# LayerNorm on ScalarE, and a shared expert spread over the routing tail and the end of a local-attention and mixture-of-experts block

### What does this kernel compute?

```python
x = x + attention(layernorm(x))          # rotary embedding; each query sees itself and the 63 tokens before it
xf = layernorm(x).reshape(4096, 128)     # (xf - mean) / sqrt(var + 1e-5)
shared = silu(xf @ sg) * (xf @ su) @ sd  # 128 -> 256 -> 128, every token
xn = xf / max(norm(xf), 1e-12)
group_scores  = xn @ unit(group_centroids).T           # 8, top 4 kept
expert_scores = xn @ unit(expert_centroids).T + bias   # 32, others masked by -1e9
gates = softmax(top 4 of the masked expert_scores)
pos = place of the pair (token, choice) in its expert's list; dropped from 640 on
buf[expert, pos] = xf[token]
out_e = (silu(buf @ wg) * (buf @ wu)) @ wd             # for each of 32 experts
routed[token] += gate * out_e[expert, pos]
return x + shared + routed
```

### What was edited?

The statistics of the first norm are taken in six groups ahead of and in the first three f steps, not pair by pair; ScalarE applies both norms as Identity with a scale and a bias, and writes all four copies of the second norm at once. The chain of small operations for the row's length becomes two operations and a power of three parts. The last quarter of a pair's weighted values moves into the next step. The slots are filled in other pieces, and the zeros are written after the last strips. Shared macro tiles 0 to 3 stand in the steps in which w and then r is the last pair, 4 and 5 behind the last step, 6 and 7 behind the last expert; the combination follows all of them. The diff, cut to its core:

```diff
     TAB = where["cos"][0]
 
-    SHARED_EARLY = 2
+
+    NM = N // 512
+    DRAIN = 4
+    EARLY = 6
 
...
+
+    def group_of(n):
+
+        return [g for g, (first, last) in enumerate(GROUPS) if first <= 2 * n < last][0]
+
+
     NB = 3
-    NZERO = NT
-    NFILL = NE
+    NZERO = 8
+
...
+            sp.dma_start(x_all[:, 4:12, :], x_v[:, 4:12, :]).then_inc(S.x_next, 16)
...
-            def zero_pairs(ts):
-                for t in ts:
-                    sp.dma_start(pairs_v[t], zero[:, :]).then_inc(S.zeroed, 16)
-
-            def fill_slots(es):
-                for e in es:
-                    sp.dma_start(slots_v[e], fill[:, :, :].rearrange("p j c -> p (j c)")).then_inc(S.filled, 16)
+            def zero_pairs():
+                per = NT // NZERO
+                for i in range(NZERO):
+                    sp.dma_start(pairs_d.rearrange("(p t k) d -> p t (k d)", p=P, k=TOPK)[:, i * per:(i + 1) * per],
+                                 zero[:, :].unsqueeze(1).broadcast_to([P, per, TOPK * D])).then_inc(S.zeroed, 16)
+
+            def fill_slots(part, first, last):
+                per = NE // NFILL
+                lo, hi = FILL_ROWS[part:part + 2]
+                for i in range(first, last):
+                    sp.dma_start(slots_v[i * per:(i + 1) * per, lo:hi].rearrange("e p c -> p e c"),
+                                 fill[lo:hi, :, :].rearrange("p j c -> p (j c)").unsqueeze(1)
+                                 .broadcast_to([hi - lo, per, ST * ROW])).then_inc(filled[part], 16)
...
-                if m < 3:
-                    fill_slots(range(8 * (m + 1), 8 * (m + 2)))
-                if 3 <= m < 11:
-                    if m == 3:
-                        sp.wait_ge(S.zero_done, 1)
-                    zero_pairs(range(4 * (m - 3), 4 * (m - 2)))
+                if m < 2:
+                    fill_slots(0, 2 + m, 3 + m)
+                elif m < 2 * len(FILL_ROWS) - 2:
+                    fill_slots(m // 2, m % 2 * 2, m % 2 * 2 + 2)
...
+            sp.wait_ge(S.zero_done, 1)
+            zero_pairs()
...
+            def first_power(group):
+                first, last = GROUPS[group]
+                pool.wait_ge(S.ve1_ready, group + 1)
+                pool.wait_ge(S.cent_len, 1)
+                g.tensor_tensor(pn[:, first:last], ve1[:, first:last], mhalf[:, 0:last - first], ALU.pow).then_inc(S.n_pow, 1)
...
+                    wait(pool, S.unit_ready, w - 1)
+                    g.tensor_tensor(pout[:, w % 2], pin[:, :, :], powers[:, :, :], ALU.pow).then_inc(S.w_pow, 1)
...
+            def shared_silu(m):
+                for h in range(2):
+                    act.wait_ge(S.sh_gu, 4 * m + (2 * h + 1))
+                    wait(act, S.sh_down, m - 1)
+                    a.activation(sact[:, m % 2, h], bank[h][:, :], ACT.Silu).then_inc(S.sh_act, 1)
...
+                values_out(w, 1)
...
+                if n is not None:
+                    act.wait_ge(S.off1_ready, group_of(n) + 1)
+                    wait(act, S.xnT_done, n)
+                    for t in (2 * n, 2 * n + 1):
+                        a.activation(xn[:, t % 2], x_all[:, t, :], ACT.Identity, bias=off1[:, t:t + 1], scale=pn[:, t:t + 1])\
+                         .then_inc(S.xn_ready, 1)
                 exponentials(0, 0)
+                if r is not None:
+
+
+                    act.wait_ge(S.off2_ready, r + 1)
+                    wait(act, dispatched[r % NB], 16 * 2 * TOPK * (r // NB))
+                    for j in range(2):
+                        a.activation(xfe[:, r % NB, j, :, 0:D], x_all[:, 2 * r + j:2 * r + j + 1, :].broadcast_to([P, TOPK, D]),
+                                     ACT.Identity, bias=off2[:, j:j + 1], scale=pout[:, r % 2, 0, j:j + 1])\
+                         .then_inc(S.xf_ready, 1)
                 if z is not None:
                     act.wait_ge(S.route, 16 * z + 15)
                     wait(act, S.gate_done, 2 * z)
                     for j in range(2):
                         a.activation(ex4[:, j], ed4[:, j], ACT.Exp, accum_out=exs[:, j:j + 1]).then_inc(S.gate_exp, 1)
                 exponentials(0, 1)
+                if w == NP - 1:
+                    shared_silu(0)
+                if r == NP - 1:
+                    shared_silu(2)
...
-                    act.wait_ge(S.xf_ready, 2 * r + 2)
-                    for j in range(2):
-                        a.copy(xfe[:, r % NB, j, 1:TOPK, 0:D],
-                               xfe[:, r % NB, j, 0:1, 0:D].broadcast_to([P, TOPK - 1, D])).then_inc(S.xf_copied, 1)
...
+            def shared_gate_up(m):
+                if m == 0:
+                    pe.wait_ge(S.w_loaded, 16 * 3)
+                    pe.wait_ge(S.p1_reduced, NU * NP)
+                    pe.wait_ge(S.exp_done, NU * NP)
+                pe.wait_ge(S.xfT_evac, 2 * m + 2)
+                for h in range(2):
+                    cols = slice(h * P, (h + 1) * P)
+                    wait(pe, S.sh_act, 2 * m + (h - 1) if m else 0)
+                    mm(bank[h][:, :], sgw[:, cols], xfT_all[:, m * 512:(m + 1) * 512], start=True, stop=True).then_inc(S.sh_gu, 1)
+                    wait(pe, S.sh_mul, 2 * m + (h - 1) if m else 0)
+                    mm(bank[2 + h][:, :], suw[:, cols], xfT_all[:, m * 512:(m + 1) * 512], start=True, stop=True)\
+                      .then_inc(S.sh_gu, 1)
+            def shared_down(m):
+                pe.wait_ge(S.sh_mul, 2 * m + 2)
+                if m == 0:
+                    pe.wait_ge(S.onorm, NP)
+                if m == 1:
+                    pe.wait_ge(S.x1_ready, NP)
+                wait(pe, S.sh_added, m - 1)
+                for j in range(4):
+                    for h in range(2):
+                        last = mm(bank[6 + m % 2][:, j * D:(j + 1) * D], sact[:, m % 2, h, j * P:(j + 1) * P], sdw[:, h, :],
+                                  start=(h == 0), stop=(h == 1))
+                last.then_inc(S.sh_down, 1)
...
+                    weighted_values(w, 1, 1)
+                if f is not None and s is not None:
+                    norm_turned()
+                if s is not None:
+                    second_scores(0, 0)
...
+                if w == NP - 1:
+                    shared_gate_up(0)
+                if r == NP - 1:
+                    shared_gate_up(2)
+                    shared_down(1)
...
+                    shared_gate_up(1)
+                    shared_down(0)
+                if r == NP - 1:
+                    shared_gate_up(3)
+                    shared_down(2)
                 if s is not None:
                     second_scores(1, 1)
-                    weighted_values(1, 0)
-                    weighted_values(1, 1)
+                    weighted_values(s, 1, 0)
...
+            for m in range(DRAIN, EARLY):
+                shared_gate_up(m)
+                shared_down(m - 1)
+            shared_down(EARLY - 1)
...
+            pe.wait_ge(S.y_evac, ST * NE)
+            for m in range(EARLY, NM):
+                shared_gate_up(m)
+                if m > EARLY:
+                    shared_down(m - 1)
+            shared_down(NM - 1)
...
-            v.memset(kS[:, :, :, :].rearrange("p x g t -> p (x g t)").bitcast(F32), 0.0).then_inc(S.strip_fill, 1)
...
+            def statistics(first, last):
+                for t in range(first, last):
+                    v.bn_stats(st1[:, t], x_all[:, t, :]).then_inc(S.st1_done, 1)
+                for t in range(first, last):
+                    dve.wait_ge(S.st1_done, t + 1)
+                    hold(dve)
+                    v.bn_aggr(mv1[:, t], st1[:, t]).then_inc(S.mv1_done, 1)
+            def variances(group):
+                first, last = GROUPS[group]
+                dve.wait_ge(S.mv1_done, last)
+                v.tensor_scalar(ve1[:, first:last], mv1[:, first:last, 1], EPS, None, ALU.add).then_inc(S.ve1_ready, 1)
+            def offsets(group):
+                first, last = GROUPS[group]
+                dve.wait_ge(S.n_pow, group + 1)
+                v.scalar_tensor_tensor(off1[:, first:last], mv1[:, first:last, 0], -1.0, pn[:, first:last], ALU.mult, ALU.mult)\
+                 .then_inc(S.off1_ready, 1)
...
+            def shared_product(m):
+                for h in range(2):
+                    dve.wait_ge(S.sh_act, 2 * m + (h + 1))
+                    dve.wait_ge(S.sh_gu, 4 * m + (2 * h + 2))
+                    v.tensor_tensor(sact[:, m % 2, h], sact[:, m % 2, h], bank[2 + h][:, :], ALU.mult).then_inc(S.sh_mul, 1)
+            def shared_add(m):
+                dve.wait_ge(S.sh_down, m + 1)
+                xs = x_all[:, 4 * m:4 * m + 4, :]
+                v.tensor_tensor(xs, xs, bank[6 + m % 2][:, :].rearrange("p (t d) -> p t d", d=D), ALU.add)\
+                 .then_inc(S.sh_added, 1)
...
-                def first_stats():
-                    if n == 2:
-                        dve.wait_ge(S.x_loaded, 16)
-                    for j in range(2):
 ```

(210 more changed lines are left out.)

87 lines of the change are left out of this document (50 added, 37 removed).

### What does the profiler show before the change?

How to read it: one execution, slowest core, us unless ns; L and a number is a source line. 1 busy time by engine, 2 the same in 40 slices (tenths; PEclk the granted TensorE clock), 3 DMA queues, 4 the chain that set the end, 5 groups by cost and what they waited for, 6 DMA issues and landing times.

```text
span 650.4 us, 20781 instructions
## 1 busy us (share of the span) xinstructions
PE 499.1 (77%) x7377; PEld 411.8 (63%) x7377; DVE 464.1 (71%) x1400; ACT 297.5 (46%) x789; POOL 327.0 (50%) x335
## 2 busy tenths in 40 slices
PE   2538897777787877877632639999999999999990
PEld 1325665555665655655531339999999999988560
DVE  6555679999999999998745526667556665753497
ACT  3215455456655545565631304555545555453310
POOL 5000011555554555555575633777777777777400
PEclk9968889999979999899985679999999999999996
DMA  8888888655666545441000014444444544531395
GB/s 276 270 255 259 264 266 249 181 130 167 208 198 179 142 110 134 132 118 45 24 19 7 9 50 126 148 143 117 127 148 139 157 150 135 164 110 36 109 376 172
DMA packets 80681, 98.32 MB, mean 151 GB/s; under 512 B 12081, under 2 KB 58959, under 8 KB 80480
## 3 DMA queue, kind: packets, MB, share of 16 engines
q1 hardware_dynamic: 66544, 82.92, 42.3%
q0 software_dynamic: 9216, 12.02, 6.0%
q10 hardware_dynamic: 4848, 2.40, 1.3%
HBM read 50.00 MB, written 54.30 MB: 160 GB/s over the span
## 4 chain that ended last, share of the span: by engine, by line
PE 31%; DVE 9%; issue 7%; POOL 4%; DMA 3%; ACT 1%; DVEq 0%; POOLq 0%; ACTq 0%
PE banks L941 14%; PE banks L967 8%; POOL expert_slots L429 4%; PE banks L952 2%; DMA pair_results<-yout,yidx 2%; PE banks L914 2%; PE banks L917 2%; PE banks L924 1%; DVE x_all L1270 1%; DVE mx L1014 1%; DVE rload L1264 1%; ACT yout L664 1%; POOL pair_results L511 1%; DVE hact L1278 1%; PE banks L758 1%
## 5 line engine op out<-in xcount | busy, mean ns | idle before, releaser
L511 POOL DMA_INDIRECT pair_results<-yout,yidx x160 | 162.4, 1015 | 67.2 <-issue 37.5
L429 POOL DMA_INDIRECT expert_slots<-xfe,sidx x128 | 126.0, 984 | 119.0 <-DVE mx L1014 52.2
L941 PE MATMUL banks<-xgT_parts,wgu_parts 128*128 128x320 f32 x768 | 132.7, 320 | 4.6 <-DVE hact L1278 4.4
L941 PEld LDWEIGHTS banks<-xgT_parts,wgu_parts 128*128 128x128 f32 x768 | 114.1, 190 | 8.5 <-DVE hact L1278 6.6
L548 ACT ACTIVATE pt<-banks 128x512 f32<-128x512 f32 x128 | 69.6, 596 | 79.2 <-PE banks L739 78.5
L1014 DVE TENSOR_REDUCE mx<-banks 128x8 f32<-128x1024 f32 x64 | 78.1, 1220 | 25.9 <-PE banks L708 25.9
L1278 DVE TENSOR_TENSOR hact<-hact,banks 128x320 f32<-128x320 f32 x128 | 56.9, 480 | 44.9 <-ACT hact L645 42.4
L664 ACT ACTIVATE yout<-banks,ypair 128x128 f32<-128x128 f32 x160 | 45.0, 372 | 76.1 <-PE banks L967 71.5
L967 PE MATMUL banks<-wdn,hact 128*128 128x128 f32 x640 | 76.6, 275 | 1.2 <-DVE hact L1278 1.2
L967 PEld LDWEIGHTS banks<-wdn,hact 128*128 128x128 f32 x640 | 75.0, 192 | 1.4 <-issue 1.4
L645 ACT ACTIVATE hact<-banks 128x320 f32<-128x320 f32 x128 | 54.0, 451 | 41.6 <-PE banks L941 40.5
(11 more groups left out here) (144 smaller groups left out, 928.4 us busy)
## 6 DMA issues: line engine op xcount, KB each, us to landing
expert_slots<-fill SPq DMA_DIRECT2D x32, 325.0 KB, 5.7
xg<-expert_slots SPq DMA_DIRECT2D x32, 325.0 KB, 3.0
pair_results<-zero SPq DMA_DIRECT2D x32, 256.0 KB
rload<-pair_results SPq DMA_DIRECT2D x16, 512.0 KB, 5.9
kS<-rotated_keys SPq DMA_DIRECT2D x32, 240.0 KB
qS<-rotated_queries SPq DMA_DIRECT2D x32, 192.0 KB
wgu<-in_L_ffn_wg_dram SPq DMA_DIRECT2D x32, 128.0 KB
wgu<-in_L_ffn_wu_dram SPq DMA_DIRECT2D x32, 128.0 KB
```

Of the source, the lines that this page charges most:

```text
L429: g.indirect_dma_start(out=slots_d, out_offset=bass.IndirectOffsetOnAxis(ap=sidx[:, m % NB, j, k:k + 1], axis=0), in_=xfe[:, m % NB, j, k, ...
L511: g.indirect_dma_start(out=pairs_d, out_offset=bass.IndirectOffsetOnAxis(ap=yidx[:, c, j:j + 1], axis=0), in_=yout[:, c, j, :], in_offset= ...
L941: last = mm(bank[2 + 2 * w + h][:, 0:CH], wgu_parts[:, e.b, wp, w, h * P:(h + 1) * P], xgT_parts[:, e.b, xp, ch * CH:(ch + 1) * CH], start ...
```

### How fast was the old version?

| what | value |
|---|---|
| time, three runs | 651.36, 653.44, 649.05 us; median 651.36 |
| the profiled execution | 652.24 us; its span 650.4 us |
| TensorE matmul busy | 499.1 us, 77% |
| VectorE busy | 464.1 us, 71% |
| GpSimd busy | 327.0 us, 50% |
| ScalarE busy | 297.5 us, 46% |
| first and last reduction of maxima (line 1014) | 37.5 and 316.0 us |
| first transposes of an expert's rows (line 952) on the chain | 385.54 us |
| last matmul of the shared expert | 630.7 us |

### What did the forecast say?

VectorE was taken to bound the kernel from about 100 to 290 us, GpSimd's dispatches the drain, TensorE with VectorE behind it the end. The sum was 651 - 19 - 2 - 3 + 2 - 5 = 624 us, range 611 to 640.

### Did it help?

The edit cost 4.4% of the run time.

The changed kernel takes 679.2 us, the median of ten runs, against 651.8 us for the kernel before: so it is 27 us slower, and 624 us had been forecast. One of the ten runs was in a slower state of the chip; the fast runs alone give a ratio of 1.0442, with a 95% interval from 1.0403 to 1.0482.

The account below looks back on a forecast made before the run.

Parts of the forecast that it names:

- the term for the start: At the start, earlier strips and lighter fill may give 3 us, less what the bundled statistics cost there.
- The steady step: From about 100 to 290 us, VectorE loses 2.0 us of an 18.4 us step; 19 us counted in all.
- discount for TensorE: In the steady steps, 21 us over some ten and a half steps counted as 19, because TensorE comes close behind.
- The last pairs: Between 290 and 330 us, moving the last weighted values takes away some waits on exponentials, 2 us won.
- The drain: Four to six shared tiles fit into idle engines but lie ahead of routing work in program order, 2 us lost.
- The end: Sixteen combinations without shared tiles between them; the store ends near 645 instead of 650, 5 us won.
- The rival: TensorE and strips hold the steady step at 18 us, shared tiles and zeros delay last routes 15 us: 656 us; slower: 0.02.

### Why was the forecast wrong?

The forecast was 624 us, 27 us less than before; the kernel takes 679.2 us, 27 us more.

**The main cause.** The step that failed is the term for the start, 3 us won by earlier strips and a lighter fill. The fill writes the empty slots of the experts, and the strips are the rotated queries and keys, which go through DRAM behind it in SyncE's queue. The forecast took the new fill by its bytes: the change writes the same 10.6 MB, with less ahead of the first strips. The bytes are the same, but the new pieces leave most of the DMA engines idle. The old pieces span 128 rows; the new ones span 52, 51 and 25. Behind two 51-row pieces the DMA engines are 0.21 busy and move 77 GB/s. Behind a batch of the old pieces they are fully busy and move 311 GB/s:

```profile
62.00:69.00 7.00, 3.38 (x75) 2.77 (x64) 2.55 (x5) 2.20 (x5) 0.00 (x0) 0.89 1.03 311
```

That row is of the kernel before (its last two columns are the DMA share and the rate). The trace also records every DMA packet with its start and its time, so one can count how many are under way at once. A row of one expert's fill is one packet of 2600 bytes, and its median time is about the same, 109 to 112 ns, for all three sizes that follow. In the changed kernel the packets of two 51-row pieces, 2.1 MB, ran most often 3 at a time and took 30.1 us, from 59.71 to 89.83 us. Two 52-row pieces in their place, in the run with one boundary moved by one row, ran most often 13 at a time and took 13.9 us. Eight of the old pieces of 128 rows, 2.7 MB, ran most often 16 at a time and took 9.5 us.

The strips stand behind the fill, so that pair 4 and pair 5 of the tiles started 34.53 and 38.14 us after the pair ahead, not 16.94 and 19.59: 36 us lost in two steps. It is shown by runs. With the boundary between the second and the third part moved by one row, to pieces of 52, 52 and 24 rows, the kernel took 640.8 us instead of 679.2. With the old fill put back and the rest of the change kept it took 633.9 us, 0.9704 of the kernel before (0.9646 to 0.9763). With the new fill alone in the kernel before it took 714.3 us (one run) against 652.8. So one row of 128 is worth 38 us; another 7 us lie between pieces of 52, 52 and 24 rows and the old ones of 128, and were not taken apart further. With the old fill the time, 633.9 us, lies in the range of 611 to 640 that was forecast, but 10 us above the forecast itself, for the reasons below.

The Trainium skill, "DMA: Bandwidth & Descriptors", section "Why a DMA increments its semaphore by 16 and not by 1", states that a transfer is spread over the largest number of engines up to 16 that divides the slowest dimension of both sides. Worked out from that as an estimate, 51 rows get 3 engines, 25 get 5, 52 get 13 and 24 get 12. The traces agree: the packets of fill ran most often 3, 5, 13 and 11 to 12 at a time, and the DMA share was 0.21 behind 51 rows, where 3 of 16 is 0.19, and 0.75 behind 52 rows, where 13 of 16 is 0.81. For 64, 48 and 16 rows the same rule gives 16 engines; their packets ran most often 14 to 16 at a time. Still the kernel took 645.6 us, no less than with 52, 52 and 24; behind the 48 and 16 rows the trace shows a median of 115 to 289 ns for a packet in place of 112 to 121. Why they take longer, the rule does not say.

**The steady step.** In the steady steps of the attention, in which one pair of tiles follows the other, VectorE was forecast to lose 2.0 us of an 18.4 us step, 19 us in all with a discount for TensorE. This was right in its mechanism, and the discount was not needed. From pair 6 to pair 15 the kernel with the old fill took 146.69 us instead of 166.75, that is 16.30 us a step instead of 18.53. One late step of the kernel before, and one of the changed kernel with the old fill (VectorE's busy time is the third of the five):

```profile
235.43:253.85 18.42, 14.16 (x355) 10.53 (x352) 17.46 (x62) 10.33 (x28) 10.02 (x10) 1.00 0.47 124
217.15:233.29 16.14, 14.25 (x355) 10.49 (x352) 15.32 (x52) 11.81 (x30) 9.51 (x9) 1.00 0.57 144
```

VectorE is busy 2.14 us less and the step is 2.28 us shorter. The zeros for the pair results, which the change also moved out of these steps, are not the reason: the kernel before issued its last ones at 199.87 us, and its step from 235.43 us still took 18.42 us. In the changed kernel with the new fill VectorE is 104.97 of 112 us busy from 200 to 312 us; it still bounds the step, and TensorE, at 98.08, did not hold it back. In its timeline the reductions of the scores' maxima now follow directly behind the gates and behind the second norm's statistics, where the first norm's statistics and the first norm had stood between:

```profile
254.95 0.17 DVE L1281 TENSOR_TENSOR xfe<-ex,exr 128x8 f32<-128x8 f32 x1
255.03 1.22 DVE L1106 TENSOR_REDUCE mx<-banks 128x8 f32<-128x1024 f32 x1
...
257.69 0.36 DVE L1179 BATCH_NORM_AGGREGATE mv<-st 128x2 f32<-128x6 f32 x2
257.98 1.23 DVE L1106 TENSOR_REDUCE mx<-banks 128x8 f32<-128x1024 f32 x1
```

**The start.** Apart from the fill, the first pair starts 3 us later in every kernel with the new norms (40.6 to 41.5 us against 37.54). The trace shows one cause, which the forecast did not look for: ScalarE applies the first norm only behind a copy of 3.59 us that clears a buffer, so that the first transposes start at 11.84 us instead of 8.75. Before, the same copy stood on ScalarE while VectorE applied the norm.

```profile
7.32 3.59 ACT L564 COPY vals<-cst 128x4096 f32<-128x4096 f32 x1
...
10.81 0.88 ACT L600 ACTIVATE xn<-x_all,off,pn 128x128 f32<-128x128 f32 x2
11.84 0.66 PE L840 MATMUL banks<-cst,xn 128*128 128x128 f32 x2 [11.84 <-ACT xn L600]
```

**The last pairs.** Moving the last weighted values was to save 2 us between pair 15 and the last maxima. Nothing was saved: the stretch grew from 26.53 us by 2.1 us, and by 2.4 us with the old fill, and it took 26.6 and 26.9 us with the pieces of 52, 52 and 24 and of 64, 48 and 16 rows. The zeros are written there now, with a DMA share of 0.90 from 312 to 330 us, against 0.18 from 290 to 330 us before. They stand there in all four of these kernels, so they alone do not explain the growth; whether they cost the 2 us that were to be saved was not tried. From the start of pair 16 to the last maxima the mean granted clock of TensorE was 0.85 and 0.91 of full speed in the two kernels in which the stretch grew, and 1.00 in the kernel before and in the two others. With the new fill alone in the kernel before, where no zeros are written there, it was 0.70, and the stretch took 28.0 us. So the growth goes with the clock; that the clock causes it was not tried.

**The drain.** Four to six tiles of the shared expert in the drain, the stretch behind the last scores, were to cost 2 us. From the last maxima to the first expert's transposes the changed kernel took 3.8 us more, and 6.5 us more with the old fill: the sign was right and the size too small. One place, of 1.3 us, is seen on the chain of work that ended last; the rest is not accounted for. The next copy towards the output projection waits on ScalarE behind a table load for the shared expert's silu and two silus; the transposes that it needs end at 367.5 us, and it starts at 368.83:

```profile
366.57 1.28 ACT L572 ACT_TABLE_LOAD   x1
367.86 1.09 ACT L572 ACTIVATE sact<-banks 128x512 f32<-128x512 f32 x2
368.83 0.38 ACT L625 COPY oT<-banks 128x256 f32<-128x256 f32 x1
```

Before, that copy followed its transposes within 0.1 us.

**The end.** The end was to be 5 us shorter, because only two shared tiles (of 512 tokens each) stand behind the last expert and the sixteen combinations run without a break. It is 5.4 us shorter, and 4.9 us with the old fill. The loads start 11.5 us after the last down projection (11.1 before), and the combination 4 us behind them:

```profile
641.53 17.57 SPq L419 DMA_DIRECT2D rload<-pair_results  x16
...
645.57 0.69 DVE L1361 TENSOR_TENSOR rload<-rload 128x512 f32<-128x512 f32 x1 [2.46 <-DMA rload<-pair_results]
```

**The rival.** As the strongest way to a slower kernel the forecast named strips that hold the steady step at 18 us, and zeros and shared tiles that push the last routes back, 656 us. Strips it was, but in two steps of the start and not in every step, and through the shape of the fill rather than the bound of the step.

### What carries over to other kernels?

A transfer is costed by its shape as well as by its bytes: when a diff cuts it anew, look at the row count of each piece, and at what stands behind it in the same queue. A long wait for a DMA beside a low DMA share, here 51.2 us of waits and a share of 0.21, is a reason to ask whether few engines carry the transfer, before the bytes are blamed; another kernel can have another cause. Where a change has several parts and one stretch holds the loss, put the part that acts there back alone: here the rest was worth a gain of 3%.

### What did the runs show of the hardware?

One row of 128 decided between a DMA share of 0.21 at 77 GB/s (51 rows, packets most often 3 at a time) and 0.75 at 202 GB/s (52 rows, 13 at a time). A slow piece also holds up the issuing of what follows: behind two 51-row pieces the next transfer took 14.31 us to issue, and 1.10 us behind eight pieces of 128 rows. And a higher share is not a higher rate: behind pieces of 48 and of 16 rows the engines were 0.86 busy at 194 to 208 GB/s, with 52 rows 0.75 busy at 202 GB/s.
